# Both column sums ahead of the values, and a second polynomial share for GpSimd

## The diff under test

VectorE's `values` is split: `sums` of both pieces now run first, then `values` of both; in the weights part the copies that are owed to the half-head before (`token_raw`, `weights`) run ahead of the sums. For half-heads 21 to 62 GpSimd does the last 256 columns of the last tile too, in a second series behind its squares; ScalarE leaves these out of Arctan, Ln and Exp, and VectorE adds their sum (`second_sums`) ahead of the second piece's values. In the last period a step of the gates (`side_work` of half-head 62) runs earlier. Around the end the last head's sums go out on two DMA queues, and the first scales are computed in two halves, the first tile's first.

```diff
-                    for piece in range(len(LAST_PIECES if ends(k, m) else EXP_PIECES)):
-                        values(k, m, piece, beside)
-                        if piece == 0 and owed(k, m, beside):
-                            before = (k, m - 1) if m else (k - 1, 3)
-                            token_raw(*before)
-                            weights(*before)
+                    if owed(k, m, beside):
+                        before = (k, m - 1) if m else (k - 1, 3)
+                        token_raw(*before)
+                        weights(*before)
+                    if ends(k, m):
...
+                    else:
+                        for piece in range(len(EXP_PIECES)):
+                            sums(k, m, piece, beside)
+                        for piece in range(len(EXP_PIECES)):
+                            if piece == 1 and second(k, m, beside):
+                                second_sums(k, m)
+                            values(k, m, piece, beside)
...
+                def second_sums(k, m):
+                    hold(dve, second_ok, seconds(k, m))
+                    nc.vector.reduce_sum(part[:, :], X[:, m % 2, BT - 1, S - SECOND:S], AX.X).then_inc(part_sum, 1)
+                    hold(dve, part_sum, 2 * seconds(k, m) - 1)
+                    hold(dve, sums_ok, (4 * k + m + 1) * len(EXP_PIECES))
+                    nc.vector.tensor_tensor(ncol[:, BT - 1:BT], ncol[:, BT - 1:BT], part[:, :], ALU.add).then_inc(part_sum, 1)
+                    hold(dve, part_sum, 2 * seconds(k, m))
...
+                def second_power(k, m):
+                    own, w = X[:, m % 2, BT - 1, S - SECOND:S], SECOND
+                    hold(pool, power_ok, 4 * k + m)
+                    hold(pool, cos_ok, mults(4 * k + m, BT - 1))
+                    power(own, w, (seconds(k, m) - 1) * POWER_STEPS, second_series)
+                    nc.gpsimd.tensor_tensor(own, series[:, 0:w], series[:, 0:w], ALU.mult).then_inc(second_ok, 1)
...
                     if has(k, m + 2):
                         for i in range(BT):
                             square(k, m + 2, i)
+                    if has(k, m + 1) and second(k, m + 1, beside):
+                        second_power(k, m + 1)
...
             # the end
-                        if ends(k, m):
-                            for dst, row in sum_rows:
-                                for own, q in sum_halves:
-                                    sp.dma_start(dst[own + 4 * (H - 1):own + 4 * H, :], evac[row:P:32, q]).then_inc(t_sums, 16)
-                            sp.dma_start(raw[P - HD:P, KC - 1, :], evac[0:HD, :]).then_inc(raw_in, 16)
+                        if ends(k, m):
+                            last_sums(sp, 0)        # ahead of the store of head_out
...
+                last_sums(act, 1)
+                act.dma_start(raw[P - HD:P, KC - 1, :], evac[0:HD, :]).then_inc(raw_in, 16)
...
-                for j in range(G):
-                    scaled(0, j)
+                scales(slice(0, P))
+                scaled(0, 0)
+                scales(slice(P, 256))
                 residual(0, 0)
                 centred(0, 0)
+                for j in range(1, G):
+                    scaled(0, j)
```

More of the change, by code:

```diff
@@ L39, in pre_ln_arccos_attention_moe_kernel @@
     TINY = 1e-12
-    WIDTH = 512
+    WIDTH, SECOND = 512, 256
     HALF_POWER = (0.22074544, 0.2747732, 0.27789333, 0.16783102, 0.04685655,
@@ L94, in pre_ln_arccos_attention_moe_kernel @@
         small2 = sb("small2", [P, 256], fp32)
+        part = sb("part", [P, 1], fp32)
         series = sb("series", [P, WIDTH], fp32)
@@ L638, in pre_ln_arccos_attention_moe_kernel @@
         power_ok = sem("power_ok")
+        second_series = sem("second_series")
+        second_ok = sem("second_ok")
+        part_sum = sem("part_sum")
         score_ok = sem("score_ok")
@@ L866, in powered, with second, seconds, rest_of @@
             return not (isinstance(k, int) and 4 * k + m in (0, NB - 1))
-        def rest_of(k, m, a, b):
+        def second(k, m, beside):
+            if beside == "weights" or not powered(k, m):
+                return False
+            return not (isinstance(k, int) and (k == 0 or (k == WEIGHTS and m == 0)))
+        def seconds(k, m):
+            return 4 * (k - WEIGHTS) + m
+        def rest_of(k, m, a, b, beside):
             skip = WIDTH if a == 0 and powered(k, m) else 0
-            return X[:, m % 2, a:b, :].rearrange("p t s -> p (t s)")[:, skip:]
+            cut_off = SECOND if b == BT and second(k, m, beside) else 0
+            return X[:, m % 2, a:b, :].rearrange("p t s -> p (t s)")[:, skip:(b - a) * S - cut_off]
         def old_token(k, m):
@@ L879, in starts, with chosen_early, last_sums @@
             return isinstance(k, int) and k == SIDE and m == 0
+        def chosen_early(k, m):
+            return isinstance(k, int) and k == LAST and m == 2
         def ends(k, m):
             return isinstance(k, int) and 4 * k + m == NB - 1
+        def last_sums(engine, a):
+            own, q = sum_halves[a]
+            for dst, row in sum_rows:
+                engine.dma_start(dst[own + 4 * (H - 1):own + 4 * H, :], evac[row:P:32, q]).then_inc(t_sums, 16)
         with nc.Block() as block:
@@ L1190, in emit @@
                         add(k, m, i)
+                    if chosen_early(k, m):
+                        side_work(k, m)
                     if has(k, m + 1):
@@ L1195, in emit @@
                         clip(k, m + 2, 0)
-                    if beside == "tail" and not starts(k, m) and not ends(k, m):
+                    if beside == "tail" and not (starts(k, m) or ends(k, m) or chosen_early(k, m)):
                         side_work(k, m)
@@ L1247, in mult, with sums @@
                         nc.vector.tensor_tensor(part, ps_cos[j % 2], part, ALU.mult).then_inc(cos_ok, 1)
-                def values(k, m, piece, beside):
+                def sums(k, m, piece, beside):
                     n = 4 * k + m
@@ L1258, in values @@
                             hold(dve, power_ok, n)
+                        if b == BT and second(k, m, beside):
+                            nc.vector.reduce_sum(ncol[:, a:b - 1], X[:, m % 2, a:b - 1, :], AX.X)
+                            nc.vector.reduce_sum(ncol[:, b - 1:b], X[:, m % 2, b - 1, 0:S - SECOND], AX.X).then_inc(sums_ok, 1)
+                            return
                         nc.vector.reduce_sum(ncol[:, a:b], X[:, m % 2, a:b, :], AX.X).then_inc(sums_ok, 1)
-                        dve.wait_ge(sums_ok, n * len(EXP_PIECES) + piece + 1)
+                def second_sums(k, m):
[5 more added lines that the diff above has]
+                    hold(dve, part_sum, 2 * seconds(k, m))
+                def values(k, m, piece, beside):
+                    n = 4 * k + m
+                    a, b = (LAST_PIECES if ends(k, m) else EXP_PIECES)[piece]
+                    if not ends(k, m):
+                        dve.wait_ge(sums_ok, (n + 1) * len(EXP_PIECES))
                     wait(dve, sum_ps, (n - 1) * BT + b)
@@ L1461, in emit @@
                         todo = []
-                    for piece in range(len(LAST_PIECES if ends(k, m) else EXP_PIECES)):
-                        values(k, m, piece, beside)
-                        if piece == 0 and owed(k, m, beside):
-                            before = (k, m - 1) if m else (k - 1, 3)
-                            token_raw(*before)
-                            weights(*before)
+                    if owed(k, m, beside):
[3 more added lines that the diff above has]
+                    if ends(k, m):
+                        for piece in range(len(LAST_PIECES)):
+                            sums(k, m, piece, beside)
+                            values(k, m, piece, beside)
+                    else:
+                        for piece in range(len(EXP_PIECES)):
+                            sums(k, m, piece, beside)
+                        for piece in range(len(EXP_PIECES)):
+                            if piece == 1 and second(k, m, beside):
+                                second_sums(k, m)
+                            values(k, m, piece, beside)
                     if beside == "weights":
                         token_norms(k, m)
+                    if chosen_early(k, m):
+                        side_work(k, m)
                     if has(k, m + 1):
@@ L1481, in emit @@
                             steps[0] = SCALE_STEPS + (k - SIDE) * PAIR_STEPS
-                        side_work(k, m)
+                        if not chosen_early(k, m):
+                            side_work(k, m)
                     if starts(k, m):
@@ L1520, in square, with power_term @@
                     nc.gpsimd.tensor_tensor(own, own, own, ALU.mult).then_inc(square_ok, 1)
[L1522 to L1527, removed]
+                def power_term(own, w, j, done):
+                    nc.gpsimd.tensor_scalar(pair[:, j % 2, 0:w], own, HALF_POWER[2 * j + 1],
```

(65 more changed lines are left out.)

## The program it belongs to

```python
q, k = l2norm(q), l2norm(k)                       # 16 heads of 16
cos = einsum('bhsd,bhtd->bhst', q, k)             # 2048 x 2048 a head
g = arccos(clip(cos, -1 + 1e-7, 1 - 1e-7))
score = (1 + g) ** -3.2
n_r, n_c = score.sum(-1), score.sum(-2)
k_tilde = score / n_r[..., :, None] / n_c[..., None, :]
out = (k_tilde / max(k_tilde.sum(-1), 1e-12)) @ v
x = x + out @ w_out.T + b_out
# then: layernorm, softmax gates, top 2 of 16 experts, 2 shared experts, residuals
```

## Baseline

| | us |
|---|---|
| median of three runs (5072.58 to 5076.3) | 5073.23 |
| the profiled execution's time | 5075.29 |
| its span | 5073.1 |
| ScalarE (ACT) busy | 4710.3 (93%) |
| VectorE (DVE) busy | 4132.7 (81%) |
| GpSimd (POOL) busy | 3291.8 (65%) |
| TensorE (PE) busy | 2972.2 (59%) |
| ScalarE busy of the 1250 us from 400 (weights) | 1221.6 |
| ScalarE busy of the 850 us from 1650 (mostly plain) | 848.9 |

### One profiled run, no edit

One profiled execution on the slowest core, in us unless ns is written; L12 is line 12 of the kernel. 1 busy time (PEld: TensorE's weight loads), 2 busy tenths in 40 slices (PEclk: granted clock), 3 DMA queues, 4 the chain that ended last, 5 costly groups with the idle time before them and its releaser, 6 DMA issues.

```text
span 5073.1 us, 39588 instructions
## 1 busy us (share of the span) xinstructions
PE 2972.2 (59%) x10488; PEld 808.5 (16%) x10622; DVE 4132.7 (81%) x4298; ACT 4710.3 (93%) x1261; POOL 3291.8 (65%) x1980
## 2 busy tenths in 40 slices
PE   5555545555555455565555656565655566466799
PEld 3001111111111000000011111111111111121344
DVE  5778898898889778777788787878888797878577
ACT  4999999999999999999999999999999999999521
POOL 3467777877787767666776677666766676667000
PEclk8667887887788766756678778697968778786899
DMA  2000000000000000000010001010100101010200
GB/s 94 5 7 22 23 26 27 23 29 18 29 23 25 30 11 11 11 7 6 13 30 31 32 27 38 10 46 10 48 17 26 37 27 37 7 49 2 85 33 13
DMA packets 98905, 132.71 MB, mean 26 GB/s; under 512 B 37095, under 2 KB 74614, under 8 KB 98743
## 3 DMA queue, kind: packets, MB, share of 16 engines
q1 hardware_dynamic: 97167, 127.55, 8.0%
q0 software_dynamic: 576, 2.10, 0.1%
q10 hardware_dynamic: 1000, 1.31, 0.1%
HBM read 98.82 MB, written 31.98 MB: 26 GB/s over the span
## 4 chain that ended last, share of the span: by engine, by line
ACT 56%; issue 17%; DVE 16%; PE 7%; DVEq 0%; DMA 0%; ACTq 0%; SPq 0%
ACT X L1631 15%; ACT X L1623 11%; ACT X L1615 9%; ACT X L1604 8%; ACT X L1651 8%; DVE ncol L1259 6%; DVE X L1247 4%; PE psum L1871 3%; ACT X L1647 2%; DVE X L1233 1%; ACT L1615 1%; PE psum L1079 1%; PE psum L1053 1%; PE psum L1094 1%; ACT L1628 1%
## 5 line engine op out<-in xcount | busy, mean ns | idle before, releaser
L1053 PE MATMUL psum<-stacks 128*128 128x512 bf16 x3962 | 1536.2, 477 | 909.5 <-DVE X L1247 490.5
L1520 POOL TENSOR_TENSOR X<-X 128x2048 f32<-128x2048 f32 x504 | 1797.4, 3601 | 101.3 <-DVE X L1233 101.3
L1247 DVE TENSOR_TENSOR X<-psum,X 128x1024 f32<-128x1024 f32 x1024 | 1180.7, 1217 | 324.8 <-ACT X L1615 312.4
L1079 PE MATMUL psum<-X,vp 128*32 128x512 f32 x4096 | 674.7, 822 | 1039.0 <-DVE vp L1272 1039.0
L1233 DVE TENSOR_SCALAR X<-psum 128x1024 f32<-128x1024 f32 x1024 | 1194.5, 1218 | 62.0 <-PE psum L1053 31.0
L1259 DVE TENSOR_REDUCE ncol<-X 128x4 f32<-128x8192 f32 x111 | 963.5, 8680 | 276.4 <-ACT X L1651 250.5
L1615 ACT ACTIVATE X<-X 128x4096 f32<-128x4096 f32 x256 | 904.9, 3606 | 0.7
L1623 ACT ACTIVATE X<-X 128x4096 f32<-128x4096 f32 (+2 forms) x192 | 871.7, 4603 | 28.2 <-DVE X L1247 28.1
L1604 ACT ACTIVATE X<-X,consts 128x10240 f32<-128x10240 f32 x126 | 889.7, 7108 | 0.0
L1631 ACT ACTIVATE X<-X,consts 128x15872 f32<-128x15872 f32 (+1 forms) x64 | 866.4, 13537 | 0.8
L1651 ACT ACTIVATE X<-X 128x7680 f32<-128x7680 f32 (+1 forms) x111 | 748.7, 6785 | 2.0
(11 more groups left out here) (213 smaller groups left out, 2029.1 us busy)
## 6 DMA issues: line engine op xcount, KB each, us to landing
V<-expert_w SPq DMA_DIRECT2D x64, 512.0 KB, 3.5
stacks<-qk_parts SPq DMA_DIRECT2D x256, 64.0 KB
stacks<-qk_parts SPq DMA_DIRECT2D x62, 192.0 KB
head_out<-evac SPq DMA_DIRECT2D x32, 256.0 KB, 2.0
qk_parts<-V SPq DMA_DIRECT2D x192, 32.0 KB, 1.6
qk_parts<-X SPq DMA_DIRECT2D x42, 128.0 KB, 2.0
expert_w<-u_t SPq DMA_DIRECT2D x17, 256.0 KB, 2.6
rows<-in_L_ffn_Wr_dram SPq DMA_DIRECT2D x16, 256.0 KB, 2.9
```

What stands on the lines that cost most here:

```text
L1053: return nc.tensor.matmul(dst, stacks[:, 1, buf, keys:keys + P], stacks[:, 0, buf, q0:q0 + n], start=True, stop=True)
L1079: mm = nc.tensor.matmul(ps_sum[32 * j:32 * j + 32, :], vp[:, i, :], X[:, m % 2, i, j * 512:(j + 1) * 512], start=(m % 2 == 0 and i == 0), ...
L1247: nc.vector.tensor_tensor(part, ps_cos[j % 2], part, ALU.mult).then_inc(cos_ok, 1)
L1520: nc.gpsimd.tensor_tensor(own, own, own, ALU.mult).then_inc(square_ok, 1)
```

## Measured

The edit cost 1.5% of the run time.

The kernel became slower: 5152.26 us (median of four runs, 5151.6 to 5153.78) against 5073.86 us, a ratio of 1.0152 (95% interval 1.0139 to 1.0165). The direction was forecast; the size was not: 5091 was predicted, with a range to 5135.

A forecast was written before the change was run, and what follows sets the result against it. ScalarE, 93% busy, was taken to bound the kernel. Weights part -26, ScalarE's saving -27, lateness +78 and the end -7 summed to about +18 us, so 5091 us, range 5040 to 5135; slower had 0.55.

The forecast's parts named there:

- The weights part: 17 half-heads where ScalarE waits 2.39 us for VectorE's multiplies; the new order was to remove nearly all, about -26 us.
- ScalarE's saving: Half-heads 21 to 62: 256 fewer columns in three functions save 0.65 us each, -27 us in all.
- The end: After the last half-heads: last sums on two queues, first tile needing half the scales, a gain of about 7 us.
- The lateness in the last half: Second series ends late, so Arctan starts late: about 9 to 12 us per four half-heads, +70 to +85 us.
- the forecast chain: Late half-head, from squares through series, values, adds, cosine and multiplies: ends near 3563.6, against Arctan's earlier start at 3560.2.
- squares' end behind Exp's end: GpSimd's squares, behind which the second series starts, were taken to end 5.9 us after Exp, at 3536.5.
- the series over 256 columns: GpSimd's second series, estimated at 14 us against 24 us for 512 columns, ending near 3550.6.
- second sum and values: VectorE's step after the second series, adding the part and making values, taken at 1.6 us.
- last adds, and on to the next multiply: TensorE's last four adds at 3.6 us, then a cosine at 0.7 us, ahead of the multiplies.
- six multiplies: VectorE's multiplies at the end of the late half-head's chain, ahead of Arctan, taken at 7 us.
- nearly nothing lost: In the plain part, without side work, the second series was to cost nearly nothing in waits.

## Looking back

### Why the prediction was right in direction and wrong in size

The main cause of the measured outcome: VectorE waits, ahead of the second piece's values, for a series that GpSimd begins only behind its squares. ScalarE's Arctan waited 145.4 us for the multiplies in place of 28.1. With the same work on GpSimd and ScalarE but no wait for the result, the kernel took 5022.08 us in place of 5152.26; without the second series at all it took 5035.17.

The measured terms: the wait in the weights part -26.6 us, ScalarE's busy time -24.9, the end -15.7, and the waits elsewhere +143.9. They add up to +76.7, and the span grew by 76.6.

- **The weights part, forecast at -26 us: right.** Its wait for the multiplies was 26.6 us and is gone. The reason given was that a small VectorE multiply, 3.30 us long, stood until GpSimd's squares ended, and that the second sum queued behind it. In the trace before, the multiply ended at 939.64 us and the last square at 939.55. With the new order and no second series the same multiply took 0.22 to 0.23 us there; it now comes when the squares are over (multiply at 935.56 us, squares' end at 928.03). The Trainium skill, "SBUF — State Buffer", section "SBUF: two separate sides", says that VectorE and GpSimd share a port pair held as an exclusive lock for a whole instruction, so that the other blocks; for VectorE it names instructions with two SBUF inputs, against a GpSimd instruction that reads SBUF. The multiply has two such inputs, and its 3.30 us agree with such a block.
- **ScalarE's saving, forecast at -27 us: about right.** Ln over 15616 columns took 13.31 us in place of 13.52, and busy time fell by 24.9 us.
- **The end, forecast at -7 us: right in sign, too small.** What follows the last Exp took 15.7 us less, and 12.9 less with the new order and no second series. The forecast counted only the sums' two DMA queues and the halved scales. It left out the last adds: before, all 64 of TensorE's instructions ran behind VectorE's last expert sum and behind all of Exp, from 4757.05 us; after, that sum ended at 4841.8, and half of the adds ran from 4842.2, while Exp still went on to 4847.9. The copy of their result began 8.6 us behind the last Exp before and 2.3 after, 6.3 of the 15.7 us. That the gates step moved ahead brought this is argued from the timelines; no run took it alone.
- **The lateness in the last half, forecast at +70 to +85 us: the step that failed, by its size.** The chain was the right one (series, second sum, values, adds, cosines, multiplies, Arctan). The waits outside the weights part rose by 143.9 us (145.4 less the 1.5 that stood there before); in a period of four half-heads they were 18.5 where 9 to 12 were forecast. For the third half-head of a period the forecast chain ended 3.4 us late, the measured one 8.1, and its terms tell where the difference comes from:

| term, us | forecast | measured |
|---|---|---|
| squares' end behind Exp's end | 5.9 | 7.4 |
| the series over 256 columns | 14 | 15.1 |
| second sum and values | 1.6 | 2.1 |
| last adds, and on to the next multiply | 4.3 | 6.2 |
| six multiplies | 7 | 6.9 |

The largest miss, 1.9 us, is TensorE's. The forecast took the adds' 3.64 us from the kernel before, from the second lot of adds of a half-head without side work, in a stretch with a granted clock of 1.00. In the late half-head the same adds took 5.57 us at a granted 0.65. The windows after the change (stretch, length, busy time and count of TensorE, its weight loads, VectorE, ScalarE and GpSimd, then the granted clock):

```profile
3564.98:3571.00 6.02, 6.02 (x32) 1.34 (x32) 0.00 (x0) 5.99 (x4) 5.17 (x9) 0.59 0.01 1
3576.16:3581.80 5.64, 5.57 (x32) 1.35 (x34) 2.36 (x2) 4.96 (x2) 3.79 (x5) 0.65 0.00 0
3582.30:3598.00 15.70, 8.27 (x28) 1.48 (x26) 15.69 (x14) 8.78 (x2) 14.23 (x14) 1.00 0.00 0
```

TensorE had stood idle 17.07 us ahead of the first stretch and 5.14 ahead of the second. Within the second the granted clock was 0.50 (1.2 GHz) until 3579.2 us and 1.00 (2.4 GHz) from 3580.2 us on. The Trainium skill, "TensorE: Matmul & The Clock Gate", section "What's actually happening", says that the throttled state, 1.2 GHz, is the default and that activity releases the 2.4 GHz; the 0.59 and 0.65 against 1.00 agree. And the trace of the kernel before had the right price: in a late half-head of the last half its last four adds took 5.34 us at 3546.03, where nothing hung on them.

The second miss, 1.5 us, is the squares' end. It was read from the kernel before, in which no half-head was late and GpSimd had no second series. With GpSimd's whole work but nobody waiting for it the squares ended 6.5 us behind Exp, so some 0.6 us came without any lateness. The other 0.9 fit a loop, which no run took alone: a late multiply delays VectorE's clips, these the next squares, and so the next series.

How a lateness feeds itself shows with the series cut to 128 columns, a kernel that took 5026.94 us. In the third half-head the wait fell from 8.11 us to 0.34, by some 7.8: 4.5 by the shorter series, 1.3 by the squares, which ended 6.1 us behind Exp, and 1.9 by the adds. TensorE stood 0.30 us ahead of them, not 5.14, and they took 3.64 us at a granted 1.00. So values that came later also met dearer adds.

In the plain part (no side work) the forecast of "nearly nothing lost" held (5.2 us of waits), but most of what ScalarE saved there went in them. GpSimd's own round shows why: 28.5 us of squares, 15.1 of the second series, on average 3.8 until the first multiply lets the next series start, and 24.0 of the first series come to some 71.3 us, and the half-heads followed each other in 71.30 us on average (71.38 before, 70.74 with the same work and nobody waiting). This fits a round that the new wait closes: through VectorE it ties the start of the first series to the end of the second.

### What to carry to other kernels

Work moved to an engine with idle time is free only if its result is ready before the engine that uses it, in its order, gets there: find the last consumer that stands in line, and count from the producer's end through every step, each at the price of that very stretch and at its clock. A lateness that feeds the start of the next round grows by more than its own term, and the round should be walked twice. A wait of zero in a kernel that is late elsewhere is not slack, so a half measure must be read anew from its own trace: with the second series kept in the last half for the first half-head of each period alone, where the whole change waited 0 to 0.4 us in seven of the eight, these seven waited 0.8 to 3.1 us.

### What the runs showed of the hardware

- The time of GpSimd's series falls far less than its columns: 24.0 us for 512, 15.1 for 256, 10.6 for 128, so a quarter of the columns costs 44% of the time. A multiply of two tiles in it takes 1.28, 0.73 and 0.46 us, a tensor by scalars 0.62, 0.40 and 0.30.
- The same 32 add instructions of TensorE took 3.64 us at a granted clock of 1.00 and 5.3 to 5.6 at 0.65 to 0.68. What went with it was not the side work: 3.64 was measured before the change in a half-head without it, 3.80 us behind the adds ahead, and with 128 columns in a half-head with it, 0.30 us behind them. In that half-head without side work the first 32 adds, ahead of which TensorE had stood 16.99 us, took 5.54 us at 0.65; the 5.34 at 0.68 before the change followed 4.10 us of standing, and the 5.57 at 0.65 after it 5.14.
